# Softmax diagonal of a self-attention stage sent through DRAM and spread over partitions by DMA, in place of a TensorE transpose

### Which function is being tuned?

```python
x: (32, 100, 256); WQ, WK, WV_down: (16, 256, 64); WV_up: (16, 64, 256)

Q = jnp.einsum('bse,ned->nbsd', inputs, WQ)
K = jnp.einsum('bse,ned->nbsd', inputs, WK)
scores = jnp.einsum('nbsd,nbSd->nbsS', K, Q) / jnp.sqrt(jnp.float32(d))
scores = jnp.triu(scores)
scores = jnp.where(scores == 0, jnp.finfo(jnp.float32).min, scores)
attn = jax.nn.softmax(scores, axis=-1)
inp_down = jnp.einsum('bse,ned->nbsd', inputs, WV_down)
v_down = jnp.einsum('nbss,nbsd->nbsd', attn, inp_down)
V = jnp.einsum('nbsd,nde->nbse', v_down, WV_up)
delta_e = jnp.mean(V, axis=0)
return inputs + delta_e
# then: x = layernorm(x + that)
```

### What was edited?

VectorE now writes one number per token, sequence and head (100x8) in place of 100x512, with the factor 1/16 folded in. A DMA on SyncE's queue writes these 800 numbers to a DRAM tensor with heads and sequences as rows and tokens along them, one element at a time. SyncE waits for its completion and starts two DMAs, one for each head of the pair, that read those rows back, each row to 64 partitions, directly into the tile that multiplies the values. The four transposes and ScalarE's copy are gone. The number is ready at the same position as before (`shares`, lag 3), and `scale_values` still has lag 5. SyncE's loads and stores move into the same pipeline of positions.

```diff
-        share = sb("a_share", [S, 2, GB, 2 * D1])
+        share = sb("a_share", [S, 2, 2 * GB])
...
+            def spread(g, c, n, u):
+
+                sp.wait_ge(share_ready, n + 1)
+                sp.dma_start(io["shares"][c % 2].rearrange("r s -> s r"), share[:, c % 2, :], allow_slow_non_contiguous=True).then_inc(rows_out, 16)
+                sp.wait_ge(rows_out, 16 * n + 16)
+                for h in range(2):
+                    sp.dma_start(shareT[64 * h:64 * h + 64, c % 2, :].rearrange("p (b s) -> p b s", b=GB),
+                                 io["shares"][c % 2].rearrange("(b h) s -> h b s", h=2)[h].partition_broadcast(D1)).then_inc(shareT_in[c % 2], 16)
+
+            def later_load_turned(g, c, n, u):
+                if c == 0:
+                    load_turned(g + 1)
+
+            def later_load(g, c, n, u):
+                if c == 7 and not (isinstance(g, int) and g == 0):
+                    load(g)
+
+            def earlier_store(g, c, n, u):
+                if c == C1 - 1:
+                    store(g)
+
             load(0)
-            load_turned(1)
-            with sp.Fori(1, G1) as g:
-                load_turned(g + 1)
-                load(g)
-                store(g - 1)
-            store(G1 - 1)
+            run(sp, [(3, spread), (0, later_load_turned), (0, later_load), (9, earlier_store)])
...
             def values(g, c, n, u):
-                pe.wait_ge(share_ready, n + 1)
-                wait(pe, shareT_evac, n)
-                for b in range(GB):
-                    last = pe.transpose(share_ps[:, S * b:S * b + S], share[:, c % 2, b, :], ident[0:S, 0:S])
-                last.then_inc(shareT_ready, 1)
...
-            def share_copy(g, c, n, u):
-                act.wait_ge(shareT_ready, n + 1)
-                wait(act, v_scaled, n - 1)
-                act.activation(shareT[:, c % 2, :], share_ps[:, 0:GS], ACT.Copy, scale=1.0 / N1).then_inc(shareT_evac, 1)
-
...
-            run(act, [(0, evacuate), (2, exps), (4, share_copy), (5, values_hi), (0, next_tokens_hi), (0, later_weights_hi)])
+            run(act, [(0, evacuate), (2, exps), (5, values_hi), (0, next_tokens_hi), (0, later_weights_hi)])
...
-                wait(dve, shareT_ready, n - 1)
+                wait(dve, rows_out, 16 * (n - 1))
                 dve.wait_ge(sums_ready, 2 * n + 2)
-                wide = lambda t: t[:, :, :].rearrange("s i b -> s (i b)").unsqueeze(2).to_broadcast([S, 2 * GB, D1])
-                dve.tensor_tensor(share[:, c % 2].rearrange("s b (h d) -> s (b h) d", h=2), wide(top), wide(inv),
-                                  ALU.mult).then_inc(share_ready, 1)
+                flat = lambda t: t[:, :, :].rearrange("s i b -> s (i b)")
+                dve.scalar_tensor_tensor(out=share[:, c % 2, :], in0=flat(top), scalar=1.0 / N1, in1=flat(inv),
+                                         op0=ALU.mult, op1=ALU.mult).then_inc(share_ready, 1)
 
             def scale_values(g, c, n, u):
-                dve.wait_ge(shareT_evac, n + 1)
+                dve.wait_ge(shareT_in[c % 2], 16 * (n - c % 2) + 32)
...
+        if "shares" not in io:
+            io["shares"] = nc.dram_tensor("shares", (2, 2 * GB, S), F32).ap()
```

More of the change, by code:

```diff
@@ L125, in self_attention @@
         exp_done, diag_ready, sums_ready, share_ready = (sem(n) for n in ("a_exp_done", "a_diag_ready", "a_sums_ready", "a_share_ready"))
-        shareT_ready, shareT_evac, v_ready, v_scaled = (sem(n) for n in ("a_shareT_ready", "a_shareT_evac", "a_v_ready", "a_v_scaled"))
+        rows_out, v_ready, v_scaled = (sem(n) for n in ("a_rows_out", "a_v_ready", "a_v_scaled"))
+        shareT_in = [sem(f"a_shareT_in{p}") for p in range(2)]
         vT_hi_made, vT_split = sem("a_vT_hi_made"), sem("a_vT_split")
```

### Where does the old version spend its time?

One profiled execution on the slowest core, in us unless ns is written; L12 is line 12 of the kernel. 1 busy time (PEld: TensorE's weight loads), 2 busy tenths in 40 slices (PEclk: granted clock), 3 DMA queues, 4 the chain that ended last, 5 costly groups with the idle time before them and its releaser, 6 DMA issues. The chain is left out here.

```text
span 1544.0 us, 33929 instructions
## 1 busy us (share of the span) xinstructions
PE 1420.4 (92%) x10786; PEld 1216.9 (79%) x10787; DVE 1067.2 (69%) x2485; ACT 729.0 (47%) x2193; POOL 557.6 (36%) x483
## 2 busy tenths in 40 slices
PE   6999999999975999999999999999999629999997
PEld 5899989999974888888888888888888417777775
DVE  6988998898874777777777777777777413344433
ACT  7888778878841443443443444444344202222221
POOL 2454444545545342343343244244234021122112
PEclk9999999999996999999999999999999859999999
DMA  3000100010003121011111111111100061011000
GB/s 144 12 12 23 33 24 15 26 32 11 21 22 102 50 77 50 27 55 52 40 54 52 27 49 52 49 45 53 48 26 25 9 191 58 30 31 31 29 28 14
DMA packets 39019, 66.82 MB, mean 43 GB/s; under 512 B 7785, under 2 KB 28745, under 8 KB 38442
## 3 DMA queue, kind: packets, MB, share of 16 engines
q1 hardware_dynamic: 33690, 51.39, 10.9%
q0 software_dynamic: 3968, 7.63, 1.6%
q10 hardware_dynamic: 1296, 7.01, 1.4%
HBM read 53.73 MB, written 12.78 MB: 43 GB/s over the span
## 5 line engine op out<-in xcount | busy, mean ns | idle before, releaser
L811 ACT ACTIVATE down<-b_bank 120x300 f32<-120x300 f32 (+3 forms) x384 | 194.1, 506 | 273.8 <-PE b_bank L708 269.6
L952 DVE TENSOR_REDUCE b_neg_max<-b_bank 125x1 f32<-125x361 f32 (+1 forms) x416 | 213.6, 530 | 104.8 <-PE b_bank L690 104.5
L626 POOL TENSOR_TENSOR b_q_hi<-b_qT_hi,b_block_of 96x500 fp32r<-96x500 f32 (+1 forms) x96 | 109.1, 1161 | 444.0 <-DVE b_qT_hi L894 444.0
L312 POOL TENSOR_TENSOR a_diag<-a_probs,a_ident 100x800 f32<-100x800 f32 x64 | 125.3, 1958 | 216.8 <-ACT a_probs L267 216.6
L267 ACT ACTIVATE a_probs<-a_scores,a_neg_max 100x100 f32<-100x100 f32 x512 | 185.7, 366 | 4.3 <-DVE a_share L359 4.2
L1168 PE MATMUL c_bank<-gate_up,c_x_T 128*128 x512 | 158.7, 463 | 0.6 <-ACT c_x_T L1218 0.6
L690 PE MATMUL b_bank<-b_k_hi,b_q_hi 97*125 97x362 f32 (+1 forms) x416 | 142.8, 346 | 2.9 <-DVE b_neg_max L952 1.9
L708 PE MATMUL b_bank<-b_q_hi,b_k_hi 98*120 98x300 f32 (+3 forms) x384 | 142.7, 372 | 0.3
L1168 PEld LDWEIGHTS c_bank<-gate_up,c_x_T 128*128 128x128 f32 x512 | 95.7, 192 | 49.5 <-issue 2.7
L708 PE MATMUL b_bank<-b_q_hi,b_k_lo 98*120 98x300 f32 (+3 forms) x384 | 132.4, 345 | 0.0
L708 PE MATMUL b_bank<-b_q_lo,b_k_hi 98*120 98x300 f32 (+3 forms) x384 | 132.2, 344 | 0.0
(11 more groups left out here) (185 smaller groups left out, 3478.9 us busy)
## 6 DMA issues: line engine op xcount, KB each, us to landing
down<-in_ctxT SPq DMA_DIRECT2D x32, 362.0 KB, 3.0
gate_up<-in_gate_up SPq DMA_DIRECT2D x15, 704.0 KB, 5.5
gate_up<-x SPq DMA_DIRECT2D x64, 100.0 KB
down<-in_down ACTq DMA_DIRECT2D x8, 768.0 KB, 8.8
c_x_tile<-sorted SPq DMA_DIRECT2D x32, 128.5 KB, 2.1
a_x_raw<-in_xT SPq DMA_DIRECT2D x9, 400.0 KB, 4.4
a_x_nat<-in_x SPq DMA_DIRECT2D x8, 400.0 KB
x<-a_y SPq DMA_DIRECT2D x8, 400.0 KB
```

The source lines that it names most:

```text
L312: pool.tensor_tensor(diag[:, c % 2].rearrange("s i b t -> s (i b) t"), probs[:, c % 2].rearrange("s i b t -> s (i b) t"), eye, ALU.mult).t ...
L626: pool.tensor_tensor(cols, raw(q[:, part, :]).unsqueeze(1).to_broadcast([PR, n, S]), block_of[:, h0:h0 + n].unsqueeze(2).to_broadcast([PR, ...
L811: act.activation(probs[0:n, j, col:col + w], exp_ps[e % 2][0:n, 0:w], ACT.Exp).then_inc(exp_done, 1)
L952: dve.tensor_reduce(neg_max[0:w, t:t + 1], stream_ps[t % 3][0:w, 0:S2], AX_X, ALU.max, negate=True).then_inc(max_done, 1)
```

### What were the times without the change?

| | |
|---|---|
| time, median of 3 runs | 1547.37 us (1546.99 to 1550.27) |
| span of the profiled execution | 1544.0 us |
| TensorE matmuls busy | 1420.4 us, 92% |
| VectorE busy | 1067.2 us, 69% |
| ScalarE busy | 729.0 us, 47% |
| GpSimd busy | 557.6 us, 36% |
| DMA packets | 39019, of which under 512 bytes 7785 |

### What was expected?

TensorE bounds first-stage steps at about 6.8 us, a chain close behind; the DMA path of about 10 us makes the period 7.4 us. That adds 0.6 us x 64 = 38 us, giving 1585 us, range 1528 to 1655.

### What happened to the run time?

The edit cost 12.8% of the run time.

The kernel after takes 1746.37 us (median of 4 runs, 1743.86 to 1749.54) against 1548.7 us for the kernel before in the same comparison: the ratio is 1.1279, 95% interval 1.126 to 1.1298. It is about 198 us slower, where 38 us were forecast, and outside the range.

What follows compares the result with a forecast made beforehand.

Steps and rivals of the forecast that it cites:

- The gain from removing the transposes: First stage, plain steps: four transposes gone from TensorE save 0.5 us a step, of which 0.15 to 0.3 us count.
- The price of the store: SyncE's DMA of 800 single elements to DRAM: 50 per engine at 80 ns, 4.0 us, plus 1.5 us fixed.
- The period: First-stage step: two periods hold VectorE's 4.8 us and a DMA path of about 10 us, so 7.4 us against 6.8.
- the forecast's formula: First-stage period is (4.8 us + DMA path L) / 2, since shares are needed two positions later; 7.4 us at L = 10.

### Why was the prediction wrong?

**The main cause of the outcome.** The change stores 800 softmax numbers a step as single 4-byte elements that lie side by side in DRAM, 100 in a row of 400 bytes. Such a store took 7.6 us to be seen as landed, of which SyncE's queue showed no packet for 5.5 us. The same elements placed 64 or 512 bytes apart landed in 2.4 to 2.5 us, and with that alone the kernel took 1545.96 and 1542.1 us against 1754.88 us with them side by side (all three multiply the values by rows of an input, so that only the store differs). Written as 100 runs of 32 bytes they landed in 1.17 us and the kernel took 1529.48 us. SyncE waits for this landing before it issues the two spreading DMAs and only then takes up the next step, so a step lasts as long as this round: 7.7 us and 1.3 us of issues, 9.1 us, in the one read from the timeline, and 9.7 us on average from 100 to 440 us, where some rounds have a load or store of 400 KB in between, against 6.8 us in the kernel before. Over the whole stage VectorE's first reduction of the diagonals (`a_top`) and its last, 63 steps on, lie 419.8 us apart before and 603.2 us after, 2.9 us more a step and 183 us in all; another 15 us pass behind the last of them. That is the 200 us by which the first stage became longer.

**Direction: right.** The forecast gave slower a chance of 0.72, for the reason that came true, that the shares would arrive too late at the multiplication. VectorE waited for them 145.4 us in 34 steps, and TensorE behind it 87.5 us.

**The gain from removing the transposes: right in size, where the shares are in time.** The forecast was 0.15 to 0.3 us a step, because a chain through the other engines stands close behind TensorE, and not the 0.5 us that the transposes take. With the store in 32-byte runs the kernel was 17.6 us faster than before, 0.27 us for each of 64 steps. With the elements 512 bytes apart, landing in 2.4 us, it was only 4.5 us faster: VectorE still waited 27.4 us of 340 for the spreading DMAs, against 5.6 us with the 32-byte runs.

**The price of the store: the term that failed.** The forecast took 80 ns for an element, the mean of far larger packets in the kernel before, divided by 16 engines, 4.0 us, plus 1.5 us fixed: 5.5 us from issue to landing. In the kernel after a packet of that queue takes 0.158 x 16 x 1746.9 / 120346 = 37 ns, less than half, and the store still takes longer. The unit was wrong. Halving the number of elements left the landing at 7.4 us, and a store split so that 96 of the 100 partitions went by themselves landed in 7.9 us, so the time goes neither by elements nor by elements per engine. It goes by how they lie in memory, which the forecast never looked at. In place of 5.5 us it took 7.7 us from the issue in the round read above, and 7.6 us of waiting behind the issue on average.

**The period: the step that failed in form.** The forecast let two periods share one transfer, (4.8 + 10) / 2 = 7.4 us, where 4.8 us is VectorE's way from scaling the values to the next ready numbers and 10 us the whole path through DRAM, as if two transfers could be under way. It had said that SyncE waits for the landing in between, but it didn't draw the conclusion that SyncE then serves one step at a time. With a whole extra position between the shares and their use the time stayed at 1749.58 us, and SyncE's wait at 265.7 us of 340. With that position and the next store issued ahead of the wait, so that two were in flight, the time fell to 1636.51 us. At the forecast's own 5.5 us the serial round would have been about 7 us (5.5 + 1.3 for the two issues, and a little for the store's), below the 7.4 us of its formula, so the missing form would have cost nothing; only at the real price do the two come apart. The formula with 7.7 us for the store, and the forecast's own 0.7 us for the second issue, 1.5 us fixed and 2.6 us for the rows read back, gives a path of 12.5 us, a period of (4.8 + 12.5) / 2 = 8.65 us and 118 us more in all. So of the 160 us by which the forecast was short, some 80 us are the price of the store and some 80 us the serial round; this split is an estimate.

**Why removing the wait didn't suffice.** With the spreading DMAs reading an input, so that nobody waited for the store, the kernel still took 1711.66 us: they landed 10.9 us after their issue in place of 3.4, behind the store in the same queue, about as long as the store's 7.5 us and their 3.4 us one after the other. The Trainium skill, in "DMA: Bandwidth & Descriptors", section "Queues, rings and completion order", says that a DMA's completion is a strongly ordered write that lands only after every earlier write of that DMA engine. The 10.9 us agree with it, and so do the 7.0 us where only the next store stood ahead. But it isn't the whole of the delay: without the wait, packets of the spreading DMAs' own data were still on record 3.3 to 7.3 us after their issue. So the slow store held up some of the data behind it and not only the completions; how much is due to each is open.

**What stays open.** Why neighbours are slow isn't settled. Elements 64 bytes apart are free of it, and so are runs of 32 bytes, two in each 64; sixteen elements in 64 bytes are not. Nothing between was tried. With the distance the stretch of DRAM grew too, from 3.2 KB a step to 51 and 410 KB, and no run tells crowding in one small stretch apart from neighbours side by side; but 3.2 KB alone isn't slow, since the 32-byte runs fill the same 3.2 KB, and 400 elements in 1.6 KB took as long as 800 in 3.2 KB. With the spreading DMAs right behind the unawaited store, a step took 9.2 us, more than (4.8 + 0.3 + 10.9) / 2 = 8.0 us from the forecast's formula with the measured landing; a part is that VectorE's 4.8 us grew, since it waited 16.7 us in 8 of 37 steps for scores from TensorE; the rest wasn't followed.

### What carries over to other kernels?

Before a DMA is put into a pipeline, ask which engine waits for its landing and what it can't issue meanwhile: the sum of one step's issues and awaited landings on that queue is a lower bound of the period, however many buffers or positions of slack there are. When data is turned on its way through DRAM, don't write single elements side by side. Writing in the order in which the data lies, in runs, or keeping single elements apart landed three to six times sooner here. Both move the scatter to the reading side, and what such a read costs no run here measured, so a correct kernel that is faster than the kernel before wasn't shown. The queue's share of packet time, 15.8% over the kernel after, didn't show the trouble; the time to look at is the one from the issue to the end of the awaited landing.

### What did the runs show of the hardware?

- Single 4-byte writes to DRAM: 800 of them, written from 100 partitions, were awaited for 7.5 us side by side and for 2.4 to 2.5 us at 64 or 512 bytes' distance, 400 side by side for 7.4 us, and 100 runs of 32 bytes for 1.17 us. The Trainium skill, "DMA: Bandwidth & Descriptors", section "Specifications", says that below 512 bytes a transfer becomes a read-modify-write. By that alone the three distances would cost the same; here the measurement shows a second condition, how close together they lie.
- A store that is slow to land also delays DMAs behind it on the same queue that have nothing to do with it: those of 100 KB went from 3.4 us to 7.0 us with the next store ahead and to 10.9 us directly behind it.
- A store from 100 partitions left 42 packets beside data in a step with two spreading DMAs; if they are completions, 16 for each of these leave 10 for the store. The Trainium skill, same title, section "Why a DMA increments its semaphore by 16 and not by 1", says that 100 partitions run on 10 engines, which agrees.
- The granted clock of TensorE averaged 0.86 of its upper level (2.4 GHz) in 100 to 440 us of the kernel after, where TensorE was busy 250.6 of 340 us, against 1.00 in the kernel before, where it was busy 323.9 us. It isn't the cause: SyncE waited for the shares only 0.3 us in that window.
